# Attention transfers issued in another order, and value products two key tiles behind the scores

### What is the reference?

```python
h = take(weight, x)                                     # (8, 1024, 192)
# causal attention on layernorm(h), 12 heads of 16
scores = einsum('bhid,bhjd->bhij', q, k) * DK ** -0.5
scores = where(tril, scores, -inf)
attn = softmax(scores, axis=-1)
h = h + einsum('bsd,od->bso', einsum('bhij,bhjd->bhid', attn, v), Wo)
# ffn(layernorm(h)): channel attention, global norm, experts, global norm
w = softmax(q.T-like @ k-like / sqrt(N))                # over the 16 channels of a head
x = layernorm_global(w @ v @ W2 + b2 + x, ln1_w, ln1_b)
m = sum of the 2 chosen of 8 experts (gelu(x @ fc + b) @ proj + b)
h = h + layernorm_global(m + x, ln2_w, ln2_b)
```

### What was edited?

The value products of a key tile are issued after the scores of two later key tiles and not one, with four probability buffers for three. All six STACK steps of a unit stand in its second half, from slot 8 to slot 18; before, three stood in the first half and three in the second. The transfer of the shift row is a job of its own, placed later than the transposes that fill it. SUMS, RECIP, BACK, SPREAD and NORM stand in other slots. The sums lie over 32 partitions of 64 elements for 128 of 16, and SPREAD is one transfer into all 128 partitions, for four of 16 partitions each. In the channel attention the weights are loaded in the order of use, each with its own semaphore, and each product waits for its own weight.

```diff
-LAG = 1
-PROBS, MAX_BANKS, SCORE_BANKS = 3, 3, 3
+LAG = 2
+PROBS, MAX_BANKS, SCORE_BANKS = 4, 3, 3
...
                          (8, "QK", dict(g=prep, half=1)), (12, "PART", dict(g=prep, half=1)),
-                         *((13 + s, "STACK", dict(g=prep, s=s)) for s in range(3))]
+                         (8, "QK", dict(g=prep, half=1)), (12, "PART", dict(g=prep, half=1))]
             if g > 0 or outs:
-                side += [(6, "SUMS", dict(g=(g - 1) % G, half=1)), (15, "RECIP", {}), (15, "BACK", {}),
-                         (9, "NORM", dict(g=(g - 1) % G, half=0))]
-            side.append((5, "SHIFT", dict(g=g, half=1)))
+                side += [(9, "SUMS", dict(g=(g - 1) % G, half=1)),
+                         (5, "NORM", dict(g=(g - 1) % G, half=0))]
+            side += [(5, "SHIFT", dict(g=g, half=1)), (7, "SHIFT_ROW", dict(g=g, half=1))]
...
         else:
-            side += [(6, "SUMS", dict(g=g, half=0)), (25, "RECIP", {}), (25, "BACK", {}), (30, "SPREAD", {})]
+            side += [(10, "SUMS", dict(g=g, half=0)), (23, "RECIP", {}), (23, "BACK", {}), (29, "SPREAD", {})]
             if g > 0 or outs:
-                side += [(3, "SPREAD", {}), (22, "NORM", dict(g=(g - 1) % G, half=1))]
+                side += [(1, "RECIP", {}), (1, "BACK", {}), (6, "SPREAD", {}), (16, "NORM", dict(g=(g - 1) % G, half=1))]
             if maxi is not None:
-                side.append((2, "SHIFT", dict(g=maxi, half=0)))
+                side += [(2, "SHIFT", dict(g=maxi, half=0)), (7, "SHIFT_ROW", dict(g=maxi, half=0))]
             if prep is not None:
                 side.append((28 if g == 1 else 4, "VALUES", dict(g=prep)))
-                side += [(1 + 4 * (s - 3), "STACK", dict(g=prep, s=s)) for s in range(3, SLOTS)]
+                side += [(8 + 2 * s, "STACK", dict(g=prep, s=s)) for s in range(SLOTS)]
...
-            sums = sb("sums", [P, HALF // 32], f32)
-            rsum = sb("rsum", [P, HALF // 32], f32)
+            sums = sb("sums", [8 * GROUP, HALF // 8], f32)
+            rsum = sb("rsum", [8 * GROUP, HALF // 8], f32)
...
-                        if kind == "SHIFT":
+                        if kind == "SHIFT_ROW":
-                            sp.wait_ge(prep_drained, before("prep", w, 1, 2))
+                            sp.wait_ge(prep_drained, before("prep", w, 1, 1))
...
-                            for h in range(GROUP):
-                                sp.dma_start(rsum_b[32 * h:32 * h + DH, :],
-                                             rsum_row[h:h + 1, :].unsqueeze(1).to_broadcast([1, DH, HALF])).then_inc(sums_spread, 16)
+                            sp.dma_start(rsum_b[:, :], rsum_row[:, :].unsqueeze(1).to_broadcast([GROUP, 32, HALF])).then_inc(sums_spread, 16)
...
-                for dst, src in ((wq_sb, wq2), (wk_sb, wk2), (wvT_sb, wvT2), (w2_sb, w2)):
-                    sp.dma_start(dst[:, :, :], src).then_inc(weights_in, 16)
+                sp.dma_start(wk_sb[:, :, :], wk2).then_inc(wk_in, 16)
+                sp.dma_start(wq_sb[:, :, :], wq2).then_inc(wq_in, 16)
+                sp.dma_start(w2_sb[:, :, :], w2).then_inc(w2_in, 16)
+                sp.dma_start(wvT_sb[:, :, :], wvT2).then_inc(wvT_in, 16)
...
                         if kind == "MIX":
                             pe.wait_ge(gram_out, before("MIX", w, KT, KT + 1))
-                            pe.wait_ge(weights_in, 16 * 4)
+                            pe.wait_ge(wk_in, 16)
```

More of the change, by code:

```diff
@@ L121, in step @@
                 side += [(0, "QK", dict(g=prep, half=0)), (4, "PART", dict(g=prep, half=0)),
-                         (8, "QK", dict(g=prep, half=1)), (12, "PART", dict(g=prep, half=1)),
-                         *((13 + s, "STACK", dict(g=prep, s=s)) for s in range(3))]
+                         (8, "QK", dict(g=prep, half=1)), (12, "PART", dict(g=prep, half=1))]
             if g > 0 or outs:
-                side += [(6, "SUMS", dict(g=(g - 1) % G, half=1)), (15, "RECIP", {}), (15, "BACK", {}),
-                         (9, "NORM", dict(g=(g - 1) % G, half=0))]
-            side.append((5, "SHIFT", dict(g=g, half=1)))
+                side += [(9, "SUMS", dict(g=(g - 1) % G, half=1)),
+                         (5, "NORM", dict(g=(g - 1) % G, half=0))]
+            side += [(5, "SHIFT", dict(g=g, half=1)), (7, "SHIFT_ROW", dict(g=g, half=1))]
             if g == 0 and outs:
@@ L240, in head_order @@
     o.add("SHIFT", g=0, half=0)
+    o.add("SHIFT_ROW", g=0, half=0)
     return o
@@ L496, in work @@
                             wait(sp, rsum_done, before("RECIP", w))
-                            sp.dma_start(sums[:, :], on[DH:P:32, w["g"], half_of(w)].rearrange("p (j e) -> p j e", j=32)).then_inc(sums_in, 16)
+                            sp.dma_start(sums[:, :], on[DH:P:32, w["g"], half_of(w)].rearrange("p (j e) -> p j e", j=8)).then_inc(sums_in, 16)
                         if kind == "BACK":
                             sp.wait_ge(rsum_done, before("RECIP", w))
-                            wait(sp, sums_spread, before("SPREAD", w, 16 * GROUP))
-                            sp.dma_start(rsum_row[:, :].rearrange("p (j e) -> p j e", j=32), rsum[:, :]).then_inc(rsum_back, 16)
+                            wait(sp, sums_spread, before("SPREAD", w, 16))
+                            sp.dma_start(rsum_row[:, :].rearrange("p (j e) -> p j e", j=8), rsum[:, :]).then_inc(rsum_back, 16)
                         if kind == "SPREAD":
@@ L707, in work @@
                         if kind == "NORM":
-                            dve.wait_ge(sums_spread, before("SPREAD", w, 16 * GROUP))
+                            dve.wait_ge(sums_spread, before("SPREAD", w, 16))
                             dve.tensor_tensor(on[:, w["g"], half_of(w)], on[:, w["g"], half_of(w)], rsum_b[:, :],
@@ L865, in build @@
             out_ps = pb("out_ps", [P, 2, HALF])
-            weights_in = sem("weights2_in")
+            wk_in, wq_in, wvT_in, w2_in = (sem(f"{name}_in") for name in ("wk2", "wq2", "wvT2", "w2"))
             const_pool = sem("const2_pool")
@@ L1114, in work @@
                         if kind == "SCORES":
+                            pe.wait_ge(wq_in, 16)
                             pe.wait_ge(chain_out, before("SCORES", w, 4, 2))
@@ L1128, in work @@
                         if kind == "UNITE":
+                            pe.wait_ge(wvT_in, 16)
                             pe.wait_ge(chain_out, before("UNITE", w, 4, 4))
@@ L1156, in work @@
                                 pe.wait_ge(rows_out_dve, before("ROWS", w, 1, 2))
+                            pe.wait_ge(w2_in, 16)
                             pe.wait_ge(out_out, before("OUT", w, 1, 1))
```

### What did one profiled run look like?

How to read it: one execution, slowest core, us unless ns; L and a number is a source line. 1 busy time by engine, 2 the same in 40 slices (tenths; PEclk the granted TensorE clock), 3 DMA queues, 4 the chain that set the end, 5 groups by cost and what they waited for, 6 DMA issues and landing times. The chain is left out here.

```text
span 1845.1 us, 28981 instructions
## 1 busy us (share of the span) xinstructions
PE 1695.0 (92%) x10362; PEld 1097.4 (59%) x10362; DVE 1035.2 (56%) x2275; ACT 854.3 (46%) x1883; POOL 426.5 (23%) x437
## 2 busy tenths in 40 slices
PE   4789899999999999999999779888699999999998
PEld 2234344453544444535444268887599999999994
DVE  4676577766777777677778236765422332223215
ACT  1165466565665665666656522333233433333331
POOL 3265321212222212122221122211202220222020
PEclk9699899999999998999999988998699999999998
DMA  2555555545444555454454300000312210222004
GB/s 56 69 80 78 70 48 53 52 45 45 43 43 49 48 53 50 47 45 43 42 50 37 14 14 1 1 1 1 106 32 65 64 46 18 64 64 57 8 1 137
DMA packets 78192, 84.92 MB, mean 46 GB/s; under 512 B 26258, under 2 KB 51220, under 8 KB 78068
## 3 DMA queue, kind: packets, MB, share of 16 engines
q1 hardware_dynamic: 74996, 77.01, 32.5%
q0 software_dynamic: 3072, 6.30, 1.6%
HBM read 31.75 MB, written 6.29 MB: 21 GB/s over the span
## 5 line engine op out<-in xcount | busy, mean ns | idle before, releaser
L621 ACT ACTIVATE prob<-score_ps 128x512 f32<-128x512 f32 (+3 forms) x1152 | 509.1, 493 | 364.6 <-PE score_ps L786 360.4
L688 DVE TENSOR_REDUCE maxima<-max_ps 128x1 f32<-128x512 f32 (+3 forms) x912 | 552.7, 652 | 199.9 <-PE max_ps L769 173.2
L764 PE MATMUL max_ps<-ks,qs 96*128 96x512 bf16 (+3 forms) x1152 | 364.4, 341 | 36.2 <-DVE maxima L688 23.6
L786 PE MATMUL score_ps<-qs,ks 98*128 98x512 bf16 (+3 forms) x1152 | 365.4, 337 | 6.3 <-DMA qs<-shift_row 3.2
L573 POOL TENSOR_SCALAR_AFFINE_SELECT prob<-prob 128x512 f32<-128x512 f32 x192 | 126.5, 659 | 668.4 <-ACT prob L621 668.3
L1639 PE MATMUL z_ps<-pj,act_h 128*128 128x192 f32 x1536 | 278.2, 326 | 0.0
L1406 ACT ACTIVATE act_h<-fc_ps,fcb 128x512 f32<-128x512 f32 x192 | 131.9, 687 | 312.7 <-PE fc_ps L1626 312.6
L786 PEld LDWEIGHTS score_ps<-qs,ks 98*128 98x128 bf16 x1152 | 103.6, 99 | 271.3 <-ACT prob L621 170.9
L1639 PEld LDWEIGHTS z_ps<-pj,act_h 128*128 128x128 f32 x1536 | 256.3, 189 | 12.7
L804 PE MATMUL o_ps<-prob,v 128*17 128x512 f32 (+3 forms) x2304 | 247.4, 502 | 8.6 <-POOL prob L573 8.0
L1626 PE MATMUL fc_ps<-x1T,fc_high 128*128 128x512 f32 x576 | 223.1, 442 | 5.2 <-DVE fc_low L1485 5.2
(11 more groups left out here) (179 smaller groups left out, 1823.6 us busy)
## 6 DMA issues: line engine op xcount, KB each, us to landing
qs<-part SPq DMA_DIRECT2D x144, 128.0 KB, 5.2
ks<-part SPq DMA_DIRECT2D x144, 128.0 KB, 5.7
pj<-in_pj_w SPq DMA_DIRECT2D x16, 576.0 KB, 5.6
rsum_b<-rsum_row SPq DMA_DIRECT2D x192, 32.0 KB
fc_raw<-in_fc_w SPq DMA_DIRECT2D x16, 384.0 KB, 3.6
fc_raw<-in_fc_w SPq DMA_DIRECT2D x32, 192.0 KB, 3.7
out_rows<-nrm SPq DMA_DIRECT2D x16, 384.0 KB, 3.1
qs<-shift_row SPq DMA_DIRECT2D x96, 4.0 KB
```

The source lines that it names most:

```text
L621: act.activation(prob[:, w["before"].get("BLOCK", 0) % PROBS, w["h"], c:HALF], score_ps[:, w["before"].get("SCORE", 0) % SCORE_BANKS, c:HALF],
L688: dve.tensor_reduce(maxima[:, w["t"], w["h"]:w["h"] + heads, w["c"]:w["c"] + 1].rearrange("p h c -> p (h c)"), max_ps[:, n % MAX_BANKS, 0: ...
L764: ins = pe.matmul(max_ps[:, n % MAX_BANKS, keys * i:keys * (i + 1)], qs[0:STACK, w["g"], w["h"] + i, P * w["t"]:P * (w["t"] + 1)], ks[0:ST ...
L786: pe.matmul(score_ps[:, w["before"].get("SCORE", 0) % SCORE_BANKS, c:HALF], ks[:, w["g"], w["h"], P * w["kt"]:P * (w["kt"] + 1)], qs[:, w[ ...
```

### What were the times without the change?

| | |
|---|---|
| time, median of 3 | 1838.71 us (1838.4 to 1839.18) |
| profiled execution | time 1846.88 us, span 1845.1 us |
| TensorE (PE) busy | 1695.0 us, 92% |
| VectorE (DVE) busy | 1035.2 us, 56% |
| ScalarE (ACT) busy | 854.3 us, 46% |
| GpSimd (POOL) busy | 426.5 us, 23% |
| PE busy in the 128 us from 316 to 444 us | 122.80 us |
| mean granted TensorE clock | 0.946 |

### What was expected?

The prediction took TensorE as the bound where the change acts, so only its idle time could go: 6 + 7 + 9 + 1.5 = 23.5 us off 1838.7 us gives 1815 us, between 1803 and 1833.

### What happened to the run time?

The edit cost 14.5% of the run time.

The changed kernel takes 2104.9 us (2100.1 to 2108.8) against 1838.6 us, a ratio of 1.1449 (1.1418 to 1.148): 14.5% slower, where 1815 us had been forecast.

The account below looks back on a forecast made before the run.

Parts of the forecast that it names:

- the single transfer as a gain: Causal attention: SPREAD as one transfer ahead of the stacks takes 9 of 22.2 us off the maxima's products' wait for VectorE.
- the six bunched stacks: Rival, causal attention: slack gone, TensorE waits 2 us in each of 23 units, 46 us back, 1861 us; slower: 0.07.
- TensorE's work staying the same: Middle of the causal attention: TensorE is busy 122.80 of 128 us; its work stays, only idle time can go.
- The value products' wait for the mask: Causal attention: one more key tile between scores and values takes 7 us off the 7.6 us wait for GpSimd's mask.
- The channel attention's wait of 6.9 us: Channel attention's start, 1087 us: with the first product's own weight first in the queue, 6 us of 6.9 us goes.
- the wait at the attention's end: End of the attention: the product's 5.3 us wait for a chain of four steps loses three issues, 1.5 us.

### Why was the prediction wrong?

**The main cause.** The copy of the reciprocals of the softmax sums to all 128 partitions (SPREAD) went from four transfers of 32 KB to one of 256 KB. It reads four rows on partitions 0 to 3, and every form that read them there moved at 24 to 32 GB/s, so the bytes doubled and the movement went from about 4.5 to about 10 us. Where VectorE waited for it, it had taken 6.4 to 7.8 us from issue to use before, and took 12.4 to 13.4 us after. It landed after VectorE wanted it, 48 times of 48. VectorE stood 319 us at the multiplication by the reciprocals (40 us before), TensorE's wait for VectorE's row maxima rose from 23 to 199 us, and the kernel from 1839 to 2105 us. With the four transfers of 32 KB put back alone the changed kernel took 1821 us. With the one transfer kept and its source rows moved to partitions 0, 4, 8 and 12 it took 1786 us, at 96 GB/s in the stretch of the spread for 25.

**The step that failed.** The prediction took the single transfer as a gain, for its three issues less and its place ahead of the stacks (the six transfer steps that stack the bf16 parts of queries and keys), and gave it 9 us off the 22.2 us that TensorE's products for the row maxima wait for VectorE. Measured, that wait came to 199 us. It did see that twice the bytes are written, but set them only against the DMA engines' spare time beside the stacks, and not against the spread's own rate. The kernel before already showed that rate. These stretches of its trace hold one spread, issued at 621.72 us, with no stack beside it:

```profile
622.00:624.00 2.00, 2.00 (x16) 1.60 (x15) 0.91 (x2) 0.74 (x3) 0.00 (x0) 1.00 0.44 20
624.00:626.00 2.00, 2.00 (x16) 1.75 (x18) 1.42 (x6) 0.09 (x1) 0.63 (x1) 1.00 0.92 28
626.00:628.00 2.00, 2.00 (x13) 0.81 (x6) 0.51 (x1) 0.60 (x1) 0.00 (x0) 1.00 0.51 17
```

A DMA share of 0.92 at 28 GB/s stands against 1.07 at 125 GB/s for the stacks: the engines count as busy while little moves. From 128 KB in about 4.5 us, 256 KB follow at 9 to 10 us. At about 0.9 us a slot (a slot is one head's score product, and a unit of 48 takes about 43 us), the change leaves 8 slots, 7 us, from SPREAD to its multiplication where 11 were, and for the other half of a unit 10 slots, 9 us, where 19 were. That alone says that VectorE will wait in every unit.

The Trainium skill, page "SBUF — State Buffer", section "Door 1: The DMA port swizzle", says that a transfer's bandwidth depends on how many of 16 ports its partitions reach, that partitions 0 to 3 reach a single one, and gives 27.6 GB/s measured for them. The traces agree, with 24 to 32 GB/s from partitions 0 to 3, and 96 GB/s once the rows lay on partitions 0, 4, 8 and 12. By that section these are four ports.

**The four-engine explanation, formed after the result, fell too.** It held that the single transfer is slow because only four of the 16 DMA engines carry it. The Trainium skill, page "DMA: Bandwidth & Descriptors", section "Why a DMA increments its semaphore by 16 and not by 1", has the number of engines follow from the sizes of the outermost dimensions, which makes four for this transfer; the share of 0.23 agrees. Yet four transfers of 64 KB, at shares up to 0.95, moved the same 25 to 29 GB/s, and the kernel took 2026 us. The one transfer with half the columns, which leaves the others out, took 1834 us, still at a share of 0.22. Going to more engines saved 79 us of 2105; halving the bytes saved 271.

**The wrong rival.** The prediction named the six bunched stacks as the way to a slower kernel, at 46 us. (It took 16 us for six of them, where its own 8 us and more for four make 12 and more.) With the four transfers of 32 KB put back, TensorE waited 8.6 us for them. They also delay the spread in the changed kernel: every second time the transfer that brings the reciprocals back stands behind them, and it was issued 8.1 us (median) after that transfer, for 2.0 us the other time; in the kernel before these were 6.4 and 2.1 us. But the same stacks stand in the kernel of 1786 us, so the way to a slower kernel was in the part that had been counted as a gain.

**Part of the cost is TensorE's clock.** Its busy time rose 75 us for the same products. In the changed kernel, during a stall of 7.6 us that ended at 708.24 us and after it:

```profile
702.00:704.00 2.00, 0.00 (x0) 0.00 (x0) 0.00 (x0) 0.00 (x0) 0.00 (x0) 0.93 0.23 25
704.00:706.00 2.00, 0.00 (x0) 0.00 (x0) 0.00 (x0) 0.00 (x0) 0.00 (x0) 0.50 0.23 24
...
710.00:712.00 2.00, 2.00 (x11) 0.53 (x4) 1.91 (x5) 0.14 (x1) 0.40 (x1) 0.50 0.00 0
...
714.00:716.00 2.00, 2.00 (x16) 1.59 (x15) 1.05 (x2) 0.83 (x3) 0.00 (x0) 1.00 0.00 0
```

The granted clock falls to 0.50 (1.2 GHz) while the engine does nothing. It still stands there when the engine works again, and later comes back to 1.00 (2.4 GHz). So a long wait is paid for a second time. The prediction put no price on the clock.

**Where the rest of the change gained, it was by the clock too.** The prediction began with TensorE's work staying the same, so that only its idle time could go. With the four transfers of 32 KB put back, the causal attention ends some 22 us earlier than before, and none of that is idle time: idle are 63 us (990 less 927), where 60 were (1012 less 952). The busy time of the same products fell by 25 us, at a mean granted clock of 0.97 for 0.95. The profiled execution before is some 8 us longer than the median, but the clocks of the timed executions, over the whole kernel, agree: 0.946 to 0.954 in all eight before, 0.956 to 0.962 in all five after the four transfers were put back. First the kernel before, then the one with the four transfers put back, then the one with its source rows apart (idle 40 us):

```profile
60.00:1072.00 1012.00, 951.87 (x6431) 442.59 (x6431) 701.52 (x1438) 595.84 (x1364) 251.12 (x322) 0.95 0.49 48
```

```profile
60.00:1050.00 990.00, 927.23 (x6431) 432.73 (x6430) 721.22 (x1438) 597.98 (x1364) 251.67 (x322) 0.97 0.51 49
```

```profile
60.00:1016.00 956.00, 915.92 (x6429) 431.29 (x6428) 719.28 (x1433) 594.87 (x1364) 251.99 (x322) 0.98 0.37 58
```

Cut into stretches of 2 us, the causal attention of the kernel before has 62 with a granted clock below 0.9, some in every batch; the kernel with the four transfers put back has 32, the one with the rows apart 20, the changed one 208. One such fall in the kernel before follows the stall of 4.22 us that ended at 204.54 us (that fewer and shorter waits are what kept the clock up was not tried by itself):

```profile
202.00:204.00 2.00, 0.00 (x0) 0.00 (x0) 1.11 (x2) 0.00 (x0) 1.82 (x3) 1.00 1.11 172
...
206.00:208.00 2.00, 1.64 (x13) 0.51 (x6) 0.97 (x3) 0.55 (x2) 0.00 (x0) 0.50 0.94 123
...
214.00:216.00 2.00, 2.00 (x9) 0.90 (x8) 0.00 (x0) 0.35 (x1) 0.00 (x0) 0.50 0.73 51
```

**What was right, and what only looks so.** The value products' wait for the mask, forecast to lose 7 us, went from 8.0 to 1.1 us in the changed kernel and to 2.6 us in the one with the four transfers put back; with the single transfer as the only change, and so one tile of lag, it stayed at 9.0 us. The channel attention's wait of 6.9 us at 1087 us, for all four weights, is gone. (The prediction calls that product the first; the Gram products, which need no weights, start at 1072.3 us.) From the first to the last of its Gram products the channel attention took 175.2 us for 179.5, and 176.9 us with the four transfers put back, so it gained 2.6 to 4.3 us where 6 were forecast. The maxima's wait, with the four 32 KB transfers put back, went from 23.4 to 18.2 us, 5 us where 9 were forecast, but 8.6 us of waits for stacks by the same products came in its place; and the wait at the attention's end rose from 5.3 to 6.7 us where it was to lose 1.5. In sum, everything but the single transfer was worth 17 us (1837.8 to 1821.0 us), against a forecast of 23.5. That the two lie near each other is in part luck: the waits that went in the causal attention were replaced by others, and the gain came by the clock.

### What carries over to other kernels?

When transfers are merged, compare the bytes and the partitions that are read, and take the rate from the trace of that very transfer, not from its neighbours: a high DMA share with few GB/s, as 0.92 at 28 GB/s here, is a reason to look at where the rows lie. For a broadcast of a few rows within SBUF, try the source rows some partitions apart, as on 0, 4, 8 and 12 here. Then compare landing time with the slots left until its first reader, since an instruction that waits at the head of an in-order queue stops all behind it (VectorE stood 319 us in this way here). Moving that reader 6 to 8 slots later gave back only 101 of the 266 us.

### What did the runs show of the hardware that was not expected?

- The place of four source rows changed the rate of one broadcast nearly fourfold, from 25 to 96 GB/s, with the same bytes and about the same share of the DMA engines.
- The DMA share doesn't tell work from waiting: 25 to 29 GB/s were moved at a share of 0.23 by one transfer and at 0.67 to 0.95 by four.
- Transfers behind the slow one were slow to be issued. The two of the shift row took SyncE 1.33 us together at 633.78 us of the kernel before, and 3.75 us behind the spread of 256 KB in the changed one. With VectorE's multiplication moved later, TensorE's waits for the shift row came to 45 us and for the stacks to 34 us.
- The granted clock, and not idle time, separates the kernel before from the changed one with the four transfers put back: 0.95 and 0.97 over the causal attention, with TensorE idle for 60 and 63 us.
